# Four attention tiles projected during the scan, and key squares computed by GpSimd

## The diff under test

Tiles 0 to 3 are measured, rounded, turned (in slot 23, in the attention output bank, then copied to `XQTF`) and projected (in slots 29 and 31) inside the scan stage; tiles 4 and 5 follow as `THIRD`, and the last two as before. The order behind the scan changes on all engines: the gates of the first half go ahead of most context pieces, the last two projections stand behind the first half's gated add, the feed-forward's first half is split (`low(2, 0)`) ahead of the second half's gates. ScalarE squares only context pieces 0 to 2; for pieces 3 to 7 GpSimd multiplies the keys in SBUF by themselves. One `keep_clock` of eight matmuls is gone. The diff, cut:

```diff
-EARLY, LAST = range(6), range(6, 8)
+FIRST, THIRD, LAST = range(4), range(4, 6), range(6, 8)
-WO_BANKS = (0, 1, 4, 5)
+WO_BANKS = (1, 1, 4, 5)
-CONTEXT_BANKS = ((6, 7), (2, 3))
+CONTEXT_BANKS = ((2, 3), (6, 7))
+ACT_SQUARES = 3
+        XQTF = LATER[:, 4 * CUT:4 * CUT + 512].bitcast(BF16).rearrange("p (k n) -> p k n", k=KD)
# GpSimd
             def squares(u):
                 pool.wait_ge(ev("ck_out"), u + 1)
+                if u >= ACT_SQUARES:
+                    keys = KRAW[u // 4][:, u % 4 * 512:u % 4 * 512 + 512]
+                    own(pool.tensor_tensor(sqj[:, u % 2], keys, keys, ALU.mult))
...
-            roots(2, 4, 4)
+            roots(2, 0, 4)
             squares(1)
             squares(2)
-            squares(3)
-            roots(3, 0, 4)
-            for u in range(4, 7):
+            roots(3, 4, 4)
+            for u in range(3, 7):
                 squares(u)
             roots(4, 4, 4)
             squares(7)
# ScalarE, in the slots
-                    if s == 29:
-                        att_rounds(EARLY[3:])
+                if m in (20, 21):
+                    act.wait_ge(ev("scales"), 3)
+                    att_rounds(FIRST[:2] if m == 20 else FIRST[2:])
+                if m == 23:
+                    act.wait_ge(ev("xq_t"), 4)
+                    act.activation(XQTF..., bank[O_BANK][:].bitcast(BF16), ACT.Copy).then_inc(ev("xqt"), 1)
                 if m == 29:
-                    act.wait_ge(ev("scales"), 3)
-                    att_rounds(EARLY[:3])
+                    act.wait_ge(ev("scales"), 4)
+                    att_rounds(THIRD)
# ScalarE, behind the slots
             def context(u):
+                if u in (4, 6):
+                    act.wait_ge(ev("gated"), u - 2)
...
-                if u >= 2:
-                    act.wait_ge(ev("ssk"), u - 1)
-                act.activation(sqj[:, u % 2], bank[...][:], ACT.Square).then_inc(ev("ck_out"), 1)
+                if u < ACT_SQUARES:
+                    if u >= 2:
+                        act.wait_ge(ev("ssk"), u - 1)
+                    ins = act.activation(sqj[:, u % 2], bank[...][:], ACT.Square)
+                ins.then_inc(ev("ck_out"), 1)
...
-            context(0); context(1); gates(0); context(2); gates(1); context(3)     # joined here
-            act.wait_ge(ev("gated"), B)
-            context(4); context(5); context(6); high(2, 0); context(7)
+            gates(0)
+            context(0); context(1); context(2); context(3)
+            high(2, 0); context(4); gates(1); context(5); context(6); context(7)
# VectorE, in the slots
-                if m == 31:
-                    attention_out(14)
                 if m == 29:
-                    levels(ATT, EARLY).then_inc(ev("scales"), 1)
+                    attention_scales(THIRD)
+                    project_out(0)
+                if m == 19:
+                    attention_scales(FIRST)
+                if m == 22:
+                    dve.wait_ge(ev("rounded"), 4 + len(FIRST))
+                    integers(ATT, FIRST, 1)
# VectorE, behind the slots
-            integers(ATT, EARLY, 1)
+            own(project_out(1))
+            pool_root(sums(halves[0]), 0, 4)
+            attention_out(14)
+            integers(ATT, THIRD, 1)
+            first_norm(1, halves[0])
             attention_out(NPAIR // 2 - 1)
             quantise(ATT, LAST, 1)
-            (all eight tiles added to X, and sums, root and norm of each half)
             gate(range(B // 2))
             add_gated(range(B // 2))
             pool_root(sums(halves[0]), 0, 4)
+            project_out(2)
+            own(project_out(3))
+            dve.wait_ge(ev("root"), 2)
+            normalise("ln", halves[0])
+            pool_root(sums(halves[1]), 4, 4)
+            first_norm(3, halves[1])
+            low(2, 0)
             gate(range(B // 2, B))
-            dve.wait_ge(ev("root"), 3)
-            normalise("ln", halves[0])
             add_gated(range(B // 2, B))
             pool_root(sums(halves[1]), 4, 4)
             dve.wait_ge(ev("root"), 4)
-            low(2, 0)
             normalise("ln", halves[1])
# TensorE: values(10) also waits for the copy of slot 23
+                if m == 23: first_half_turned()
+                if m == 29: project(0)
+                if m == 31: project(1)
...
-            transpose_xq(T, EARLY, DECAY_BANKS[0]); keep_clock(4, 2); project all; context(0..2)
-            turned_gates(0); turned_gates(1); context(3); turned_gates(2); turned_gates(3)
-            context(4..6); transpose_xn(2, 0); context(7); keep_clock(8, 6)
+            transpose_xq(T, THIRD, DECAY_BANKS[0]); keep_clock(4, KT_BANK); context(0)
+            transpose_xq(T, LAST, DECAY_BANKS[0]); turned_gates(0); turned_gates(1)
+            project(2); project(3); context(1..3)
+            transpose_xn(2, 0); context(4); turned_gates(2); turned_gates(3); context(5..7)
```

More of the change, by code:

```diff
@@ L872, in _ @@
                         heads_out(s // 2 - 1)
-                    if s == 29:
-                        att_rounds(EARLY[3:])
                 if m == NS:
                     y_out(0)
+                if m in (20, 21):
[3 more added lines that the diff above has]
+                    act.wait_ge(ev("xq_t"), 4)
+                    act.activation(XQTF.rearrange("p k n -> p (k n)"), bank[O_BANK][:].bitcast(BF16), ACT.Copy
+                                   ).then_inc(ev("xqt"), 1)
                 if m == 29:
-                    act.wait_ge(ev("scales"), 3)
-                    att_rounds(EARLY[:3])
+                    act.wait_ge(ev("scales"), 4)
+                    att_rounds(THIRD)
                 if m >= 4 and (m % 4 > 1 or m in (4, 8, 12, 20)) and done < 16:
@@ L888, in context @@
                 t, q = u // 4, u % 4
+                if u in (4, 6):
+                    act.wait_ge(ev("gated"), u - 2)
                 act.wait_ge(ev("cv_mm"), u + 1)
                 act.activation(VV[:, t, q * 512:q * 512 + 512], bank[CONTEXT_BANKS[u % 2][1]][:], ACT.Copy)
-                act.activation(KRAW[t][:, q * 512:q * 512 + 512], bank[CONTEXT_BANKS[u % 2][0]][:], ACT.Copy)
-                if u >= 2:
-                    act.wait_ge(ev("ssk"), u - 1)
-                act.activation(sqj[:, u % 2], bank[CONTEXT_BANKS[u % 2][0]][:], ACT.Square).then_inc(ev("ck_out"), 1)
-            act.wait_ge(ev("o_mm"), NPAIR // 2)
+                ins = act.activation(KRAW[t][:, q * 512:q * 512 + 512], bank[CONTEXT_BANKS[u % 2][0]][:], ACT.Copy)
+                if u < ACT_SQUARES:
+                    if u >= 2:
+                        act.wait_ge(ev("ssk"), u - 1)
+                    ins = act.activation(sqj[:, u % 2], bank[CONTEXT_BANKS[u % 2][0]][:], ACT.Square)
+                ins.then_inc(ev("ck_out"), 1)
             for k in range(KD):
-                act.wait_ge(ev("xq_t"), 3 + k)
-                act.activation(XQT[:, k, 0:6 * P], bank[DECAY_BANKS[k]][:].bitcast(BF16)[:, 0:6 * P], ACT.Copy
+                act.wait_ge(ev("xq_t"), 5 + k)
+                act.activation(XQT[:, k, 4 * P:6 * P], bank[DECAY_BANKS[k]][:].bitcast(BF16)[:, 4 * P:6 * P], ACT.Copy
                                ).then_inc(ev("xqt"), 1)
-            act.wait_ge(ev("xq_t"), 5)
-            act.activation(XQT[:, 0, 6 * P:], bank[2][:].bitcast(BF16)[:, 6 * P:], ACT.Copy).then_inc(ev("xqt"), 1)
-            context(0)
             def gates(half):
@@ L909, in gates @@
                                    scale=ny[:, t:t + 1], bias=nt[:, t:t + 1]).then_inc(ev("sz"), 1)
-            context(1)
             gates(0)
-            context(2)
-            gates(1)
-            context(3)
+            for u in range(4):
+                context(u)
             def high(L, half):
@@ L922, in high @@
                                    ).then_inc(ev("xn_hi"), 1)
-            act.wait_ge(ev("gated"), B)
-            for u in range(4, 7):
+            high(2, 0)
+            context(4)
+            gates(1)
+            for u in range(5, 8):
                 context(u)
-            high(2, 0)
-            context(7)
             for i in range(T + 2):
@@ L1130, in quantise, with xqt_out @@
                 integers(src, tiles, n)
-            def xqt_high(n, b, cols):
+            def xqt_out(n, k, b, cols):
                 dve.wait_ge(ev("xq_t"), n)
-                dve.tensor_copy(XQT[:, 1, cols], bank[b][:].bitcast(BF16)[:, cols]).then_inc(ev("xqt"), 1)
+                dve.tensor_copy(XQT[:, k, cols], bank[b][:].bitcast(BF16)[:, cols]).then_inc(ev("xqt"), 1)
             for name in ("cm", "scan"):
@@ L1158, in _ @@
             dve.tensor_scalar(T2f, T2f, MAGIC + 1, MAGIC - 1, ALU.min, ALU.max).then_inc(ev("w0_bound"), 1)
-            xqt_high(2, 1, slice(0, TOK))
+            xqt_out(2, 1, 1, slice(0, TOK))
             def queries_keys(i):
@@ L1278, in attention_out, with attention_scales, project_out, first_norm @@
                 ).then_inc(ev("on0"), 1)
+            def attention_scales(tiles):
```

(91 more changed lines are left out.)

## The program it belongs to

```python
x = x + _L0_attn_ref(_layernorm(x), w_q, w_k, w_v, w_o)   # ends in _bitlinear(out, w_o)
x = x + _L0_xattn_ref(ctx_1024, _layernorm(x), ...)       # scan: y * silu(z), z = _layernorm(x)
x = x + _L0_ffn_ref(_layernorm(x), c_fc, c_proj)
x = x + _L1_attn_ref(_layernorm(x), ...)
x = x + _L1_xattn_ref(_layernorm(x), ctx_1024, ...)
#   k = rmsnorm((ctx @ Wk).reshape(B, 256, 16, 128), gk);  v = ctx @ Wv
x = x + _L1_ffn_ref(_layernorm(x), ...)

sx = 127.0 / max(abs(x), axis=-1)          # in _bitlinear, for each token
xq = clip(round(x * sx), -128, 127) / sx
```

## The kernel as it stood

| what | value |
|---|---|
| time, median of 2 runs | 398.97 us (398.25 to 399.69) |
| profiled execution | 399.81 us |
| its span (slowest core, 6) | 398.1 us |
| busy PE / DVE / ACT / POOL | 87% / 70% / 59% / 49% |
| VectorE's last scan step (L1254) ends | 203.7 us |
| first feed-forward matmul | 242.4 us |
| first row maximum of the feed-forward (L1372) | 247.0 us |

### One profiled run, no edit

The page is one execution under the profiler, slowest core; times in us unless marked ns, Lnnn a source line. Parts: engine busy times, 40 slices in busy tenths (PEclk is TensorE's granted clock), DMA queues, the critical chain, the costliest instruction groups (busy, mean ns, idle before and its releaser), DMA issues.

```text
span 398.1 us, 6130 instructions; the slowest of 8 cores (385.8 to 398.1 us)
## 1 busy us (share of the span) xinstructions
PE 347.1 (87%) x2137; PEld 241.8 (61%) x2140; DVE 280.6 (70%) x591; ACT 235.9 (59%) x434; POOL 196.1 (49%) x183
## 2 busy tenths in 40 slices
PE   6999866979999999988778688896889798999997
PEld 3444234758676777766455335684667596985675
DVE  0878969786999999999976787999752335525231
ACT  2765996436766766666664964995547336642221
POOL 8372598785999999899600673675100000000000
PEclk9988855877888888889999998999989998999999
DMA  7913969993654957543200050003796140000000
GB/s 193 324 36 73 247 179 223 202 237 104 182 152 136 282 182 195 156 146 105 91 0 2 2 211 2 0 2 115 267 286 270 56 170 0 0 2 0 2 0 13
DMA packets 16272, 48.23 MB, mean 121 GB/s; under 512 B 2473, under 2 KB 3538, under 8 KB 14834
## 3 DMA queue, kind: packets, MB, share of 16 engines
q1 hardware_dynamic: 16242, 47.84, 40.7%
HBM read 43.40 MB, written 4.44 MB: 120 GB/s over the span
## 4 chain that ended last, share of the span: by engine, by line
PE 55%; DVE 18%; ACT 12%; DMA 6%; POOL 5%; issue 3%; SPq 1%; DVEq 0%; POOLq 0%; ACTq 0%
PE bank L1518 39%; PE decays L1518 6%; PE bank L1745 4%; DMA QST<-q_parts 4%; DMA CTXP<-ctxT_dram 2%; DVE rm L1372 2%; ACT decays L764 2%; DVE DA L1254 2%; DVE bank L1231 2%; DVE stats L1087 1%; POOL PROD L591 1%; DVE XNT L1254 1%; PE decays L1957 1%; POOL scan_mem L580 1%; ACT PRT L781 1%
## 5 line engine op out<-in xcount | busy, mean ns | idle before, releaser
L580 POOL TENSOR_TENSOR scan_mem<-DTU,QTC 128x1024 f32<-128x1024 f32 x32 | 75.6, 2363 | 1.8 <-DMA QTC<-rows_b 1.1
L612 POOL TENSOR_TENSOR ny<-nv,halves_down 128x4 f32<-128x4 f32 (+1 forms) x8 | 7.2, 903 | 106.7 <-DVE nv L1096 106.5
L1518 PE MATMUL bank<-KST,QST 128*128 128x128 f32 (+1 forms) x128 | 34.0, 357 | 11.8 <-DVE bank L1231 9.3
L764 ACT ACTIVATE decays<-UD,A 128x510 f32<-128x510 f32 x64 | 41.3, 679 | 2.9 <-DVE DA L1254 1.6
L1254 DVE TENSOR_TENSOR_SCAN DA<-decays,scan_mem 128x1024 f32<-128x1024 f32 x16 | 36.6, 2289 | 3.6 <-ACT decays L764 2.7
L1745 PE MATMUL bank<-identf,PROD 128*128 128x128 f32 x256 | 38.7, 302 | 0.0
L1254 DVE TENSOR_TENSOR_SCAN XNT<-decays,scan_mem 128x1024 f32<-128x1024 f32 x16 | 36.5, 2284 | 2.5 <-issue 1.6
L1518 PEld LDWEIGHTS bank<-KST,QST 128*128 128x128 f32 x128 | 24.4, 237 | 16.5 <-DVE bank L1231 7.9
L1745 PEld LDWEIGHTS bank<-identf,PROD 128*128 128x128 f32 x256 | 33.2, 155 | 1.0 <-issue 0.2
L1518 PE MATMUL bank<-QST,KST 128*128 128x512 f32 x64 | 30.0, 469 | 3.3 <-ACT PRT L781 1.3
L591 POOL TENSOR_TENSOR PROD<-DA,LATER 128x704 f32<-128x704 f32 x15 | 25.3, 1686 | 5.6 <-DVE DA L1254 4.7
(11 more groups left out here) (371 smaller groups left out, 889.7 us busy)
## 6 DMA issues: line engine op xcount, KB each, us to landing
QTC<-rows_b SPq DMA_DIRECT2D x16, 512.0 KB, 5.8
LATER<-rows_b SPq DMA_DIRECT2D x15, 352.0 KB, 5.2
KST<-k_parts SPq DMA_DIRECT2D x32, 128.0 KB, 3.0
QST<-q_parts SPq DMA_DIRECT2D x32, 128.0 KB, 3.3
WEA<-we_dram SPq DMA_DIRECT2D x4, 768.0 KB, 9.8
WQ<-wq_dram SPq DMA_DIRECT2D x1, 2048.0 KB, 7.7
UD<-wo_dram SPq DMA_DIRECT2D x1, 2048.0 KB, 9.1
X<-x_dram SPq DMA_DIRECT2D x1, 1024.0 KB, 7.6
```

Of the source, the lines that this page charges most:

```text
L580: pool.tensor_tensor(DBU[:, m % 2].rearrange("p (k n) -> p k n", k=KD), DTU[:, :, cs], BROW[:, m % 4].unsqueeze(1).broadcast_to([P, KD, 51 ...
L612: pool.tensor_tensor(ny[:, t0:t0 + tiles], nv[:, t0:t0 + tiles], halves_down[:, 0:tiles], ALU.pow).then_inc(ev("root"), 1)
L764: ins = act.activation(DAP[:, 2 * k:2 * k + 2, 1:], DT[:, k, half * 512:half * 512 + 512].rearrange("p (b l) -> p b l", b=2)[:, :, 1:], AC ...
L1518: return pe.matmul(o, l, r, start=start, stop=stop)
```

## Expected

VectorE, with GpSimd, was taken to bound the scan slots. The scan ends 2.3 us later, but the first row maximum comes at 245.2 instead of 247.0: net 1.8 gained, perhaps 1 more; 396.5 us, 8 in 10 within 392.5 to 401.0.

## Timing with the edit

New time over old: 1.0667, so slower.

| what | before | changed |
|---|---|---|
| first measurement, median | 399.26 us (10 runs, 396.47 to 411.37) | 425.82 us (11 runs, 417.64 to 427.75) |
| ratio, 95% interval | | 1.0667 (1.0592 to 1.0742) |
| repeated on another chip, median | 398.27 us (7 runs) | 407.01 us (4 runs) |
| ratio, 95% interval | | 1.0219 (1.0120 to 1.0318) |
| last scan step ends, median of the 8 profiled cores | 197.5 us | 206.7 us (206.6 in the repeat) |

The change is slower both times; whether by more than 2% is not settled by the repeat, whose interval starts at 1.2%. In every execution of the changed kernel in the first measurement at least one pair of cores had a low granted clock (mean over the pair's whole span 0.82 to 0.89 where others had about 0.95), in the repeat one of four had, so the ratio of 1.0667 contains that clock, and 1.0219 is that of the executions without it.

What follows compares the result with a forecast made beforehand.

Steps and rivals of the forecast that it cites:

- the scan stage's additions: Scan stage, VectorE: maxima 1.4 us, integers 1.0, small operations 0.5, projection's sums 0.8, less 1.4 given back; scan ends 2.3 later.
- the term for waiting on GpSimd: Scan stage: no time was added for VectorE waiting on GpSimd, though both were taken to bound the slots.
- the chain: Behind the scan: variances at 225.8, root, GpSimd's pieces, last root, then VectorE's loop; first row maximum 245.2 instead of 247.0.
- an own multiply: Behind the scan, GpSimd: squaring 512 key columns adds 1.2 us to each piece, half of 2.36 for 1024.
- a piece: Behind the scan, GpSimd: each piece of key sums takes 2.9 us with its wait, against 1.63 before.
- The second half's variances: Behind the scan: ready at about 225.8 us, ahead of the root and GpSimd's remaining pieces.
- The first feed-forward matmul: Behind the scan, TensorE: no longer waits for the second half's root and starts 5 us or more earlier.
- ScalarE's roundings: End of the scan: they leave ScalarE's busy end, so the attention chain there is shorter by nearly 2 us.
- The rival on the slow side: GpSimd's squares beside VectorE's wide adds: pieces 1.5 us longer, VectorE's loop 5 late, about 404 us; no separate chance given.

## Looking back

### Why the time rose where a small gain was forecast

**The main cause: VectorE's scalings in the scan stage wait for GpSimd's instruction in flight.** From slot 19, where the new work starts, to the last scan step the changed kernel takes 9.0 us more than the kernel before (61.1 against 52.1 us on the cores at full clock; 60.9 us on a second chip). Two scalings of four columns took 2.67 us in slot 19, and the integers of four tiles 3.33 us in slot 22, where their own lengths are 0.34 and 1.0; one of them ran 2.20 us and ended within 0.03 us of GpSimd's 2.39 us product. With just these operations taken to ScalarE, the stretch took 53.8 us, and the kernel 398.5 us, a ratio to the kernel before of 1.0085 where the changed kernel's, on another chip, was 1.0219. A spare scaling of 128x4 elements in each of 16 slots of the kernel before made those slots 19.3 us longer (86.8 us) than a spare reciprocal in the same places (67.5 us), which cost almost nothing (67.4 us without them, though the 16 are 2.7 us long, so a short addition that does not wait is not even paid in full there). The Trainium skill, SBUF — State Buffer, section "Who interferes with whom", says that VectorE's copies and scalings can run in a mode that uses two ports, one pair of which is shared with GpSimd, and that whichever of the two engines issues first keeps that pair for its whole instruction while the other is fully blocked; operations with two inputs in SBUF contend with GpSimd's reads as well. By that rule the reduction and the reciprocal, with one input each and outside that mode, would run free; the trace agrees (1.21 and 0.18 us).

**The step that failed.** The forecast priced the scan stage's additions at their own length: 1.4 us for the maxima of four tiles, 1.0 for their integers, 0.5 for small operations and 0.8 for the projection's sums, less 1.4 that slot 29 gives back, 2.3 us in sum. It was 9.0. The lengths came from a stretch behind the scan where GpSimd was idle (two tiles' integers in 0.49 us), and the term for waiting on GpSimd was put at nothing, although the forecast had GpSimd busy 28.5 of 30 us in this stage: it counted as a second limit of the slot and not as something that VectorE's own operations would have to wait for. The waits are about 4.7 us (2.67 + 3.33 less the lengths 0.34 + 1.0). The lengths are 3.0: maxima and reciprocal 1.4, the waiting operations' own 1.3, slot 29 0.3 more than before. The last 1.3 us are lost behind the holes of 4.5 and 3.1 us in TensorE's work, behind which its granted clock fell (0.50 behind the first), and went away with the waits. Without the waits the stage would so have come near the forecast.

**The part behind the scan.** The forecast had the chain right: GpSimd's pieces of key squares with the second half's root between them, and the reduction of the key sums gating VectorE's loop. It took an own multiply for 1.2 us (measured 1.04) and a piece for 2.9 (2.7). But by its sum the first row maximum would come a good 4 us sooner behind the scan, and it came 2 later (45.1 and 45.4 us from the last scan to that maximum, against 43.2; this stretch is called the tail below). Two terms were off. The second half's variances were to come sooner and came as before (33.1 us behind the last scan, before 33.4): the gates of the second half wait for a root and four activations of ScalarE, which end at 230.8 us, 28 behind the last scan. And GpSimd waited 2.0 us for the sixth of the eight pieces, which the new order puts behind those gates. With the squares back on ScalarE the tail was 43.0 us, with TensorE's two idle stretches behind the scan filled by spare matmuls 43.7, against 44.9 on the same chip with the changed order and the scalings of the scan stage on ScalarE. Both shorten the same chain, since the late pieces come from TensorE at a low clock (0.50 at 230 to 232 us) and are then squared by GpSimd; how much each costs by itself is not shown. The first feed-forward matmul did come sooner behind the last scan (34.5 against 38.7 us, the two cores shown), 4.3 of the 5 forecast, and gained nothing, since VectorE's loop waits for the key sums.

**ScalarE's roundings** left the busy end of the scan as forecast, but the nearly 2 us that this was to save did not come: the maxima of the last two attention tiles began 8.9 us behind the last scan on all eight cores, before 8.1 on seven of eight.

**From the stages to the time.** 9.0 us and 2 us are more than the 8.7 us by which the time rose in the repeat, since the time is that of the slowest core. That of the kernel before, core 6, had a clock of 0.81 in most of the scan stage and ended its last scan at 203.7 us, where its cores at full clock ended at 192.0 to 196.5; the repeat's slowest, core 0, ended it at 209.7. So 6.0 us of the slowest cores' difference come from the scan and 1.8 from the tail, and these two profiled executions are 8.0 apart.

**The low clock.** The first measurement stands at 425.8 us, 26.6 above the kernel before, the repeat on another chip at 407.0, 8.7 above. From slot 19 on and in the tail the two agree within 0.3 us. What is on top in the first is a granted clock of about 0.81, which is neither of the two levels of 1.2 and 2.4 GHz. In its profiled execution two cores had it from 237 us to the end: they needed 168.4 us from the first row maximum to the end where another core needed 150.6. In eight of its ten other executions a pair of cores had a mean of 0.82 to 0.83 over its whole span, so a low clock nearly throughout; where it set in is not on record. In the scan stage four cores had 0.81 from 18 us to about 175 us in both kernels, and in the kernel before none had it behind the scan. Whether the change invites this clock on that chip is open. It came in one of four executions of the repeat; on a third chip it came in one of 13 of the kernel before (411.1 us, 0.90 on four cores) and in one of five of the changed kernel with all squares on ScalarE (418.7 us, 0.87 on four cores), and the four executions with TensorE's idle stretches filled there had none, which is too few to tell. The Trainium skill, TensorE: Matmul & The Clock Gate, section "Seeing it yourself", describes a clock at 13/16 of the full one that a current limit imposes on a whole die once three of its cores run dense matmuls. The rows agree in the size, 0.81, and in that several cores have it together, but not in the whole die: two cores of a die had it while the die's other two had not. No run here shows what starts it.

**The rival on the slow side** that the forecast named (GpSimd's squares slowed by VectorE's wide additions, 404 us) was not it: the pieces took 2.7 us. The loss lay between the same two engines, but in the scan stage, and it was VectorE that waited.

### What to carry to other kernels

Before work is moved into a stage where GpSimd is busy, ask of each VectorE operation whether it is one that waits for GpSimd: price a scaling by the length of GpSimd's instructions there and not by its own, above all where it is tiny. Here reductions and reciprocals did not wait, and ScalarE did the same scalings in 0.19 to 0.30 us. A stage's price for moved work must come from rows inside that stage, and in a balanced stage a wait on one engine is soon a hole on TensorE, with a low clock behind it (here 4.5 us and a granted clock of 0.50).

### What the hardware showed beyond that

- A VectorE scaling of 128x4 elements took 0.17 us alone, 1.34 in the median of 16 beside GpSimd's 1.68 us product and 2.20 beside one of 2.39. A reciprocal of the same elements took 0.17 in the same place.
- A VectorE scaling of four tiles (128x256 each) took 1.50 us before and 2.85 where GpSimd's multiply of 1.04 us had started 0.06 us ahead of it.
- A hole of 4.5 us in TensorE's work was followed by a granted clock of 0.50 in the window from 152 to 156 us. With the holes behind the scan filled by spare matmuls, the time from the last scan to the first row maximum was 43.7 us, against 44.9 without them on the same chip.
- A clock of 0.81 stood on two pairs of cores from 18 us to about 175 us, in both kernels, or on one pair from 237 us to the end. TensorE was busy nearly without a pause in the microseconds before it set in, but so it was at 14 to 18 us on cores that kept the full clock.
